# GpSimd's low parts of two weight sets, in halves, each released by VectorE's progress

## The chip, the cores and the metric

The kernel runs on one core of a Trainium2 chip. The metric is the device time of one execution in microseconds (us). Two kernels are compared by the median of several executions each.

## The reference

One decoder layer with a layer norm behind each of its three sublayers; x is 8 x 256 tokens of 512 numbers.

```python
x = layernorm(x + attn(x, w_qkv, w_proj))              # 16 causal heads, quantised projections
x = layernorm(x + long_conv(ctx, ctx, x, ssm, D))      # per head of 8: kv outer products,
                                                       # causal convolution along the tokens, times q
gates = softmax(x @ router_w.T)                        # 8 experts, the two best of each token
routed = sum over the two: g_e * (silu(x @ wg_e) * (x @ wu_e)) @ wd_e      # H = 352
shared = (silu(x @ sg) * (x @ su)) @ sd                # HS = 704
x = layernorm(x + routed + shared)
```

## The kernel before, in words

The attention and the convolution fill the first half of the time. The part that the diff touches begins where the last convolution product is done: the second layer norm, the router's logits, and the first two jobs of the shared expert, interleaved by an order written out by hand for each engine.

The 2048 tokens lie as 16 tiles of 128 in `xs`; a chunk c is two tiles (256 tokens). The shared expert's 704 hidden columns are two sets u of 352. A job multiplies one chunk with one set: gate and up products (`gate_and_up`, L2068) in three blocks f of hidden columns (128, 128, 96), `sil` and `hh` on ScalarE (`gated`), `hr` and `hl` on VectorE (`hidden`), then the down product (`down`, L2101). All products are made of three: every operand a is split into a high part (a copy rounded to the type that TensorE reads, made by ScalarE) and a low part (a minus the high part), and high x high, low x high and high x low are added up. For rows, `xh` is ScalarE's (L1544) and `xl` VectorE's (L1818). For the weight sets 0 and 1 of the shared expert, the high parts `wh` are ScalarE's (L1539) and the low parts `wl` GpSimd's (`low_part`, L1476). Set n has three weights: i = 0 gate and 1 up (128 x 1408 each, that is 4 blocks of 352), i = 2 down (128 x 1024 and, for the last 96 rows, 96 x 512). For all later sets VectorE makes the low parts itself.

The staging buffers `stg` for i = 0, 1, 2 exist once. SP loads the next set into one of them (`gate_up`, `down_weights`) when its low part is done: it waits on the semaphores `wlo_gu` (gate and up) and `wlo_d` (down). TensorE waits on the same semaphores before it uses a weight.

VectorE's order in this part, chunk by chunk: `conv_rows` adds the transposed convolution output to two tiles (`xs<-xs,psum`, L1681); `variance` takes statistics of them (L1687, L1690) and writes `ve` (L1693); GpSimd raises `ve` to the power -1/2 (`rstd_guess`, L1482); `scales2` refines that with five operations on 128 x 2 elements (L1699 to L1703), the last of which raises `shift2_ready`; ScalarE then normalises the tiles (`normalise`, L1550), TensorE transposes them (`turn_tokens`, L1987), ScalarE writes `xh`, VectorE `xl` (`low_rows`). From the fourth chunk on this is one loop whose step is

```python
hidden(*hidden_rows)      # job 0, f = 0, 1, 2, then job 1, f = 0, 1, 2
low_chunk(f + 1)
if f + 4 < NA: conv_rows(f + 4)
if f + 3 < NA: scales2(f + 3)
if f + 4 < NA: variance(f + 4)
```

TensorE's step is `gate_and_up`, the transposes of the next chunk, the router's logits (`logits`, `turn_logits`) and, in three of the six steps, two tiles of convolution output (`turn_conv`, L1976). When all eight chunks have logits, VectorE chooses the experts of each token (`choose`) and places the tokens in slots (`place`); GpSimd then scatters the rows to their slots (32 indirect DMAs, L1502), and the jobs of the routed experts follow, one after another, on TensorE. The other chunks of the shared expert come last, with the third layer norm.

GpSimd runs its instructions in the order of its program. A wait holds up all that stands behind it. Until the scatter that order is: low parts of set 0 and of set 1, with the eight `rstd_guess` between them.

Of the kernel before, what the change touches and what calls it, by code (L numbers as in the profile page):

```python
# [9 lines left out]
F32 = mybir.dt.float32  # L10
# [3 lines left out]
ALU = mybir.AluOpType  # L14
# [4 lines left out]
P = 128  # L19
# [5 lines left out]
def build(nc, A):  # L25
# [4 lines left out]
    KC = C // P  # L30
# [10 lines left out]
    LB = L // P  # L41
    I = N // HK
    E, _, F = A["wg"].shape
    J = 2 * P
    JT = J // P
# [15 lines left out]
    with ExitStack() as ctx:  # L61
        where = [(nc.sbuf_base + 31) // 32 * 32]

        def sb(name, shape, dt=F32):

            size = 4 if dt in (F32, F32R, I32) else 2
            for n in shape[1:]:
                size *= n
            size = (size + 31) // 32 * 32
            where[0] += size  # L70
            assert where[0] <= nc.sbuf_usable_end, (name, where[0])
            return nc.alloc_sbuf_tensor_at(name, shape, dt, offset=where[0] - size)

        def sem(name):
            return ctx.enter_context(nc.semaphore(name))
# [831 lines left out]
        half = sb("half", [P, POOL_SUMS, I, I // 2])  # L907
        quarter = sb("quarter", [P, POOL_SUMS, I, I // 4])
        end_b = where[0]

        E, _, F = A["wg"].shape
        FT = [(f, min(P, F - f)) for f in range(0, F, P)]
        NF = len(FT)
# [3 lines left out]
        stg = [sb("stg_g", [P, KC, F]), sb("stg_u", [P, KC, F]), sb("stg_d", [P, NF, C])]  # L917
# [231 lines left out]
        NA = NT // JT  # L1149
# [6 lines left out]
        wh, wl = [], []  # L1156
# [90 lines left out]
        shift2_ready = sem("shift2_ready")  # L1247
# [20 lines left out]
        wlo_gu = sem("wlo_gu")  # L1268
        whi_d = sem("whi_d")
        wlo_d = sem("wlo_d")  # L1270
# [4 lines left out]
        hl_ready = sem("hl_ready")  # L1275
# [12 lines left out]
        with nc.Block() as block:  # L1288
# [82 lines left out]
            def split_rows(i):  # L1371

                if i < 2:
                    return [(slice(0, P), slice(0, KC))]
                return [(slice(0, P), slice(0, F // P)), (slice(0, F % P), slice(F // P, NF))]
# [94 lines left out]
            @block.gpsimd  # L1470
            def _(pool):

                def low_part(n, i):
                    pool.wait_ge(whi_gu if i < 2 else whi_d, 2 * n + i + 1 if i < 2 else n + 1)
                    for r, k in split_rows(i):
                        ins = nc.gpsimd.tensor_tensor(wl[n][i][r, k, :], stg[i][r, k, :], wh[n][i][r, k, :].bitcast(F32), ALU.subtract)  # L1476
                    ins.then_inc(wlo_gu if i < 2 else wlo_d, 1)

                def rstd_guess(g):
                    part = slice(LG2 * g, LG2 * (g + 1))  # L1480
                    pool.wait_ge(ve2_ready, g + 1)
                    nc.gpsimd.tensor_tensor(g2[:, part], ve2[:, part], mhalf[:, part], ALU.pow).then_inc(g2_ready, 1)  # L1482

                low_part(0, 0)
                rstd_guess(0)
                low_part(0, 1)
                rstd_guess(1)
                rstd_guess(2)
                low_part(0, 2)
                rstd_guess(3)  # L1490
                low_part(1, 0)
                rstd_guess(4)
                low_part(1, 1)
                for g in range(5, NA):
                    rstd_guess(g)
                pool.wait_ge(yT_ps, NT)
                low_part(1, 2)

                pool.wait_ge(slot_ready, 1)
                for t in range(NT):  # L1500
                    for w in range(2):
                        nc.gpsimd.indirect_dma_start(out=xg_rows, out_offset=bass.IndirectOffsetOnAxis(slot_i[:, w, t:t + 1], 0),  # L1502
                                                     in_=xs[:, t, :], in_offset=None).then_inc(s_scat, 16)

                pool.wait_ge(s_y, 16 * RJOBS)

                def fetch(i):
                    c = FO[i]
                    for t in range(JT):
                        for w in range(2):  # L1510
                            nc.gpsimd.indirect_dma_start(out=got[i % 2][:, t, w, :], out_offset=None, in_=yg_rows,  # L1511
                                                         in_offset=bass.IndirectOffsetOnAxis(slot_i[:, w, JT * c + t:JT * c + t + 1], 0))\
                              .then_inc(s_got[i % 2], 16)
                fetch(0)
                fetch(1)
                for i in range(NA):
                    if i + 2 < NA:
                        pool.wait_ge(got_used, i + 1)
                        fetch(i + 2)

                    pool.wait_ge(ve3_ready, i + 1)
                    if i:
                        pool.wait_ge(own_f["m4"], i)
                    nc.gpsimd.tensor_tensor(g3[:], ve3[i % 2][:], mhalf[:, 0:JT], ALU.pow).then_inc(g3_ready, 1)
# [651 lines left out]
```

## Time and profile before

| | |
|---|---|
| median of 3 runs | 1063.37 us (1062.89, 1063.37, 1067.82) |
| profiled execution, its own time | 1061.71 us |
| its span, first to last instruction | 1059.8 us |
| TensorE matmul busy | 943.3 us, 89% of the span |
| VectorE busy | 759.3 us, 72% |
| ScalarE busy | 465.6 us, 44% |
| GpSimd busy | 312.4 us, 29% |

The profile is of one execution. A busy time counts each instruction from its start to its end, waiting for a port or a memory included; waiting on a semaphore is not counted as busy. In the rows, PE is TensorE, DVE VectorE, ACT ScalarE, POOL GpSimd, and SPq the queue from which SP issues its DMAs. L1476 is line 1476 of the kernel; `out<-in` are the names of the tiles, with buffer numbers left out, so that `n` stands for n1 and n2, and `wl_g` for the low part of the gate weights of either set.

### The profile page before, as it was taken

Reading aid. Unit: us, or ns where it says so; the run is one execution under the profiler, and the core shown is the slowest. Engines: PE = TensorE matmul, PEld = TensorE weight load, DVE = VectorE, ACT = ScalarE, POOL = GpSimd, SP = SyncE. Lnnn points to the kernel's source line nnn. Section 1 sums busy time; section 2 is a strip of 40 time slices with the busy share of each in tenths; the row PEclk is TensorE's granted clock in tenths of the full one; section 3 lists DMA queues with packets and bytes.
Section 4 is the critical chain, followed back from the end, with each engine's and each line's share of the span. In section 5 each row is a group of like instructions: output and inputs, shape, how many; then the busy total and the mean of one; then the engine's idle time right before and its main releaser. Section 6 shows DMA issues by size and latency. Waiting matters only on the chain.

```text
span 1059.8 us, 18908 instructions
## 1 busy us (share of the span) xinstructions
PE 943.3 (89%) x6636; PEld 818.7 (77%) x6652; DVE 759.3 (72%) x1511; ACT 465.6 (44%) x747; POOL 312.4 (29%) x469
## 2 busy tenths in 40 slices
PE   0679999998984999999578989999999999999994
PEld 0567777777763877777467989999999999999994
DVE  6675887878655699999897552577667667665666
ACT  1525676656651300000255212466566666662332
POOL 2431233311331477777442056000000000005332
PEclk9959999999996999999789999999999999999998
DMA  8323444335501143434400055477888788845333
GB/s 319 75 58 69 103 101 101 90 92 140 140 1 44 50 128 110 129 112 128 140 28 1 2 208 203 150 244 244 290 264 281 257 261 279 248 161 167 120 120 119
DMA packets 80577, 153.17 MB, mean 145 GB/s; under 512 B 7576, under 2 KB 35352, under 8 KB 80512
## 3 DMA queue, kind: packets, MB, share of 16 engines
q1 hardware_dynamic: 73088, 129.23, 39.6%
q0 software_dynamic: 7424, 23.08, 7.3%
q8 instruction: 41, 0.67, 0.3%
q14 instruction: 24, 0.20, 0.1%
HBM read 98.06 MB, written 33.11 MB: 124 GB/s over the span
## 4 chain that ended last, share of the span: by engine, by line
PE 36%; DVE 8%; POOL 3%; issue 2%; ACT 1%; DMA 1%; POOLq 0%; ACTq 0%
PE psum L2068 19%; PE psum L2101 11%; POOL xg L1502 3%; PE psum L2079 3%; PE psum L1995 2%; DVE hl L1829 1%; DVE stats L1687 1%; DVE xs L1681 1%; DVE xl L1818 1%; PE psum L1987 1%; DVE n L1699 0%; DVE hr L1827 0%; ACT hh L1575 0%; DVE got L1871 0%; ACT xh L1544 0%
## 5 line engine op out<-in xcount | busy, mean ns | idle before, releaser
L1138 PE MATMUL psum<-kv,toep 128*128 128x288 f32 x640 | 155.4, 406 | 0.8 <-ACT cT L1036 0.8
L1138 PEld LDWEIGHTS psum<-kv,toep 128*128 128x128 f32 x640 | 121.6, 190 | 34.5 <-ACT cT L1036 1.0
L1511 POOL DMA_INDIRECT got<-yg,slot_i x32 | 32.6, 1018 | 343.4 <-DMA yg<-yout 301.8
L2068 PE MATMUL psum<-xh,wh_g 128*128 128x256 f32 (+1 forms) x384 | 111.1, 289 | 3.5 <-issue 3.5
L1575 ACT ACTIVATE hh<-hr 128x256 fp32r<-128x256 f32 (+1 forms) x96 | 40.2, 418 | 157.8 <-DVE hr L1827 157.8
L2068 PE MATMUL psum<-xl,wh_u 128*128 128x256 f32 (+1 forms) x384 | 108.7, 283 | 0.0
L2068 PE MATMUL psum<-xh,wh_u 128*128 128x256 f32 (+1 forms) x384 | 108.4, 282 | 0.0
L2068 PE MATMUL psum<-xl,wh_g 128*128 128x256 f32 (+1 forms) x384 | 108.3, 282 | 0.0
L2068 PE MATMUL psum<-xh,wl_u 128*128 128x256 f32 (+1 forms) x384 | 108.2, 282 | 0.0
L2068 PE MATMUL psum<-xh,wl_g 128*128 128x256 f32 (+1 forms) x384 | 107.8, 281 | 0.0
L2101 PE MATMUL psum<-wh_d,hh 128*128 128x512 f32 (+1 forms) x213 | 83.9, 394 | 0.0
L2101 PE MATMUL psum<-wh_d,hl 128*128 128x512 f32 (+1 forms) x213 | 83.8, 393 | 0.0
L2101 PE MATMUL psum<-wl_d,hh 128*128 128x512 f32 (+1 forms) x213 | 83.0, 390 | 0.0
L1829 DVE TENSOR_TENSOR hl<-hr,hh 128x256 fp32r<-128x256 f32 (+1 forms) x96 | 48.8, 508 | 47.5 <-ACT hh L1575 47.5
L570 DVE TENSOR_REDUCE cx<-psum 128x3 f32<-128x384 f32 x128 | 66.2, 554 | 22.3 <-PE psum L762 20.4
L2068 PEld LDWEIGHTS psum<-xh,wh_g 128*128 128x128 f32 (+1 forms) x384 | 69.1, 180 | 5.2 <-issue 4.2
L1043 ACT ACTIVATE kv<-cT 128x256 f32 (+1 forms) x32 | 13.2, 416 | 134.5 <-PE psum L1138 134.4
L2068 PEld LDWEIGHTS psum<-xh,wl_u 128*128 128x128 f32 (+1 forms) x384 | 69.8, 182 | 0.0
L2068 PEld LDWEIGHTS psum<-xl,wh_g 128*128 128x128 f32 (+1 forms) x384 | 69.1, 180 | 0.8
L458 ACT ACTIVATE pt<-psum 128x768 f32<-128x768 f32 x64 | 51.5, 805 | 40.9 <-PE psum L801 40.1
L2068 PEld LDWEIGHTS psum<-xh,wl_g 128*128 128x128 f32 (+1 forms) x384 | 69.5, 181 | 0.0
L2068 PEld LDWEIGHTS psum<-xh,wh_u 128*128 128x128 f32 (+1 forms) x384 | 69.5, 181 | 0.0
(303 smaller groups left out, 2518.5 us busy)
## 6 DMA issues: line engine op xcount, KB each, us to landing
stg_g<-in_wg SPq DMA_DIRECT2D x23, 704.0 KB, 5.5
stg_u<-in_wu SPq DMA_DIRECT2D x23, 704.0 KB, 5.8
stg_d<-in_wd SPq DMA_DIRECT2D x23, 512.0 KB, 4.2
xg<-zero SPq DMA_DIRECT2D x32, 312.0 KB, 3.7
toep<-krow SPq DMA_DIRECT2D x32, 256.0 KB, 3.4
xrow<-xg SPq DMA_DIRECT2D x16, 512.0 KB, 4.9
yg<-yout SPq DMA_DIRECT2D x16, 512.0 KB, 5.7
qst<-hi SPq DMA_DIRECT2D x48, 128.0 KB, 2.4
```

Source lines behind the costliest of these rows:

```text
L458: nc.scalar.activation(pt[:, p % 2], psum[:, s:s + 2, 0:N + P], ACT.Exp, scale=SCALE).then_inc(exp_done, 1)
L570: ins = nc.vector.tensor_reduce(cx[:, :, h], psum[:, 7 - h % 2, 0:N + P].rearrange("p (a n) -> p a n", n=P), X, ALU.max)
L1043: nc.scalar.activation(kv[e][:, :, DIAG:PAIRN], a[:, :, ds(I * h, I)], ACT.Square).then_inc(kv_sq, 1)
L1138: ins = mm(psum[:, 4 * e + lb, :].rearrange("p (b n) -> p b n", n=YROW)[:, :, 0:PAIRN], toep[e][:, d], kv[e][:, mb * B:(mb + 1) * B, :], s ...
L1502: nc.gpsimd.indirect_dma_start(out=xg_rows, out_offset=bass.IndirectOffsetOnAxis(slot_i[:, w, t:t + 1], 0), in_=xs[:, t, :], in_offset=Non ...
L1511: nc.gpsimd.indirect_dma_start(out=got[i % 2][:, t, w, :], out_offset=None, in_=yg_rows, in_offset=bass.IndirectOffsetOnAxis(slot_i[:, w, ...
L1575: nc.scalar.activation(hh[j.e][0:w, f, :], hr[0:w, f, :], ACT.Copy).then_inc(hh_ready, 1)
L1829: tt(hl[j.e][0:w, f, :], hr[0:w, f, :], hh[j.e][0:w, f, :].bitcast(F32), ALU.subtract).then_inc(hl_ready, 1)
L1995: ins = nc.tensor.transpose(psum[:, TR + t, k * P:(k + 1) * P], xrow[r.e][:, t, k * P:(k + 1) * P], ident[:])
L2068: ins = mm(psum[0:w, f, i * J:(i + 1) * J], ww[j.wp][i][:, k, f0:f0 + w], xx[j.xe][:, k, :], start=(k == 0 and ww is wh and xx is xh), sto ...
L2079: ins = mm(psum[:, i, 0:F], xx[j.xe][:, k, 0:P], ww[j.wp][i][:, k, :], start=(k == 0 and ww is wh and xx is xh), stop=(k == KC - 1 and ww ...
L2101: ins = mm(psum[:, DN + t, :], aa[j.e][0:w, f, t * P:(t + 1) * P], ww[j.wp][2][0:w, f, :], start=(f == 0 and aa is hh and ww is wh and (al ...
```

## The change

The low part of a weight is made by two instructions instead of one (for the down weights there were two before): half 0 covers blocks 0 and 1, half 1 blocks 2 and 3 (for the down weights the last 96 rows). The semaphore `wlo_gu` or `wlo_d` is raised behind the second half, so its readers wait for both, as before. The gate weights of set 0 are made as soon as their high part is there. Each other half has one more wait ahead of it: on `shift2_ready`, that is the end of the scales of chunk g (`behind_scales`), or on `hl_ready`, that is the end of the f-th hl (`behind_hidden`, counted over both jobs). The order in GpSimd's program changes with that: the halves and the eight `rstd_guess` alternate so that the two halves of a weight stand apart.

```diff
-                def low_part(n, i):
+                def low_half(n, i, half):
                     pool.wait_ge(whi_gu if i < 2 else whi_d, 2 * n + i + 1 if i < 2 else n + 1)
-                    for r, k in split_rows(i):
-                        ins = nc.gpsimd.tensor_tensor(wl[n][i][r, k, :], stg[i][r, k, :], wh[n][i][r, k, :].bitcast(F32), ALU.subtract)
-                    ins.then_inc(wlo_gu if i < 2 else wlo_d, 1)
+                    k = slice(2 * half, min(2 * half + 2, KC if i < 2 else NF))
+                    r = slice(0, F % P if i == 2 and half else P)
+                    ins = nc.gpsimd.tensor_tensor(wl[n][i][r, k, :], stg[i][r, k, :], wh[n][i][r, k, :].bitcast(F32), ALU.subtract)
+                    if half:
+                        ins.then_inc(wlo_gu if i < 2 else wlo_d, 1)
...
+                def behind_scales(g, n, i, half):
+                    pool.wait_ge(shift2_ready, g + 1)
+                    low_half(n, i, half)
+
+                def behind_hidden(f, n, i, half):
+                    pool.wait_ge(hl_ready, f + 1)
+                    low_half(n, i, half)
+
-                low_part(0, 0)
+                low_half(0, 0, 0)
+                low_half(0, 0, 1)
                 rstd_guess(0)
-                low_part(0, 1)
+                behind_scales(0, 0, 1, 0)
                 rstd_guess(1)
+                behind_scales(1, 0, 1, 1)
                 rstd_guess(2)
-                low_part(0, 2)
+                behind_scales(2, 0, 2, 0)
                 rstd_guess(3)
-                low_part(1, 0)
+                behind_hidden(0, 0, 2, 1)
+                behind_scales(3, 1, 0, 0)
                 rstd_guess(4)
-                low_part(1, 1)
-                for g in range(5, NA):
-                    rstd_guess(g)
+                behind_hidden(1, 1, 0, 1)
+                behind_scales(4, 1, 1, 0)
+                rstd_guess(5)
+                behind_hidden(2, 1, 1, 1)
+                rstd_guess(6)
+                rstd_guess(7)
                 pool.wait_ge(yT_ps, NT)
-                low_part(1, 2)
+                behind_hidden(4, 1, 2, 0)
+                behind_hidden(5, 1, 2, 1)
```

## Rows read from the trace of the kernel before

**Rows 1.** Chain that ended last, 510 to 625 us: start, length, engine, tile, line.

```profile
523.02 2.74 DVE n L1699
...
535.36 1.96 DVE n L1699
537.34 1.23 DVE n L1700
...
541.63 3.37 DVE hl L1829
...
550.74 3.43 DVE hl L1829
...
573.41 2.58 DVE hl L1829
...
617.60 1.13 POOL xg L1502
```

**Rows 2.** GpSimd's timeline, 520 to 660 us: start, length, line, operation.

```profile
518.60 3.20 POOL L1476 TENSOR_TENSOR wl_g<-stg_g,wh_g 128x1408 fp32r<-128x1408 f32 x1 [3.56 <-ACT wh_g L1539]
...
522.58 3.15 POOL L1476 TENSOR_TENSOR wl_u<-stg_u,wh_u 128x1408 fp32r<-128x1408 f32 x1
...
534.90 3.63 POOL L1476 TENSOR_TENSOR wl_d<-stg_d,wh_d 128x1024 fp32r<-128x1024 f32 x2
...
541.56 3.16 POOL L1476 TENSOR_TENSOR wl_g<-stg_g,wh_g 128x1408 fp32r<-128x1408 f32 x1
...
573.32 3.79 POOL L1476 TENSOR_TENSOR wl_d<-stg_d,wh_d 128x1024 fp32r<-128x1024 f32 x2
```

**Rows 3.** GpSimd's groups by shape, 515 to 600 us: busy us, mean ns of one.

```profile
L1476 POOL TENSOR_TENSOR wl_u<-stg_u,wh_u 128x1408 fp32r<-128x1408 f32 x2 | 6.4, 3186 | 0.0
...
L1476 POOL TENSOR_TENSOR wl_d<-stg_d,wh_d 128x1024 fp32r<-128x1024 f32 x2 | 4.8, 2386 | 0.0
L1476 POOL TENSOR_TENSOR wl_d<-stg_d,wh_d 96x512 fp32r<-96x512 f32 x2 | 2.7, 1366 | 0.0
```

**Rows 4.** VectorE's timeline, 505 to 622 us; in brackets the idle time before.

```profile
518.96 0.69 DVE L1681 TENSOR_TENSOR xs<-xs,psum 128x512 f32<-128x512 f32 x1 [0.17 <-PE psum L1976]
...
521.16 0.67 DVE L1693 TENSOR_SCALAR ve<-mv 128x2 f32<-128x2 f32 x1
...
531.20 1.29 DVE L1818 TENSOR_TENSOR xl<-psum,xh 128x512 fp32r<-128x512 f32 x2 [0.93 <-ACT xh L1544]
...
565.75 0.42 DVE L1827 TENSOR_TENSOR hr<-sil,psum 128x256 f32<-128x256 f32 x1
566.65 0.43 DVE L1829 TENSOR_TENSOR hl<-hr,hh 128x256 fp32r<-128x256 f32 x1 [0.48 <-ACT hh L1575]
567.57 1.29 DVE L1818 TENSOR_TENSOR xl<-psum,xh 128x512 fp32r<-128x512 f32 x2 [0.49 <-ACT xh L1544]
...
569.97 0.15 DVE L1699 TENSOR_TENSOR n<-g 128x2 f32<-128x2 f32 x1
...
570.83 1.28 DVE L1687 BATCH_NORM_STATS2 stats<-xs 128x6 f32<-128x512 f32 x2
...
572.42 0.17 DVE L1693 TENSOR_SCALAR ve<-mv 128x2 f32<-128x2 f32 x1
```

**Rows 5.** TensorE's timeline, 505 to 575 us.

```profile
528.15 1.97 PE L1987 MATMUL psum<-ident,xs 128*128 128x128 f32 x8 [5.01 <-ACT xs L1550]
...
562.24 1.09 PE L1987 MATMUL psum<-ident,xs 128*128 128x128 f32 x8
...
566.01 0.36 PE L2068 MATMUL psum<-xh,wh_g 128*128 128x256 f32 x1
...
571.94 0.36 PE L2068 MATMUL psum<-xh,wh_g 128*96 128x256 f32 x1
```

**Rows 6.** ScalarE's timeline, 500 to 622 us.

```profile
569.15 0.38 ACT L1571 ACTIVATE sil<-psum 128x256 f32<-128x256 f32 x1
```

**Rows 7.** DMA issues, 515 to 580 us: KB each, median us from issue to landing.

```profile
stg_u<-in_su SPq DMA_DIRECT2D x1, 704.0 KB, 4.3
```

## Prediction

> **What bounds the kernel now.** I read the chain that ended last first, for the stretch from 510 to 625 us, where the changed GpSimd instructions run. It follows VectorE, with short legs on ScalarE and TensorE, up to the first scatter of GpSimd at 617.60 [rows 1]. Behind that scatter come 31 more, the loads of the gathered rows, and the routed jobs. So every microsecond that VectorE loses here moves the end by one, as long as nothing else becomes later than VectorE.
>
> The reader is to see six odd pieces in that chain: two-element operations (n) of 2.74, 1.96 and 1.23 us, and hl operations of 3.37, 3.43 and 2.58 us [rows 1]. The same operations in other steps take 0.15 (n) and 0.43 us (hl) [rows 4]. The next view is GpSimd's timeline. Each n ends some 0.03 us behind a low part: 523.02 + 2.74 = 525.76 against 522.58 + 3.15 = 525.73, and 537.34 + 1.23 = 538.57 against 534.90 + 3.63 = 538.53. Each hl, which has some 0.4 us of its own to run, ends 0.28 behind one: 545.00 against 541.56 + 3.16 = 544.72, and 575.99 against the first of the two instructions from 573.32, 2.39 us long, at 575.71 [rows 1 to 3]. VectorE gets in between two GpSimd instructions for one operation: n at 535.36 ends at 537.32, just behind the first piece of wl_d (534.90 + 2.39), and the next n waits for the second piece. So a VectorE operation that reads two SBUF tensors waits until the running GpSimd instruction is over.
>
> Not every operation does. The addition of a convolution tile (one input in PSUM) at 518.96 took 0.69 us in the middle of a low part that ran from 518.60 to 521.80, and only the tensor-with-constant ve at 521.16 was stretched, to 0.67 from 0.17, ending 0.03 after that part [rows 2, 4].
>
> **The change part by part.** Twelve halves replace six low parts. What counts is which VectorE operation each half lies beside.
>
> A half's duration is not in the trace. For 1408 elements the row is 3.186 us, for 1024 it is 2.386, for 512 it is 1.366 [rows 3]. The line through the last two gives 1.75 us for 704 elements, the line through the first two 1.72. Half of 3.186 is 1.59, which would need no fixed part at all. I take 1.72; bounds are 1.59 and 1.79. Two pieces in a row took 3.63 against 2.39 + 1.37, so they overlap by 0.13 [rows 2, 3].
> The Trainium skill (GPSIMD Engine Reference, Performance versus the Vector engine) puts a two-input tensor operation at about 2.6 cycles an element at 1.2 GHz, which for 704 elements is an estimate of 1.53 us with no fixed part. The three rows above are not proportional to their sizes, so the rows decide here; by the page's price the sum below would be about 0.7 us larger.
>
> I write S for the start of a statistics pair in VectorE's variance. In the steady step the scales' last operation starts 0.07 before S and lasts 0.16 us, GpSimd starts some 0.07 after a releasing write (low part after wh, guess after ve), and ve starts at S + 1.59 (572.42 - 570.83) and ends 0.17 later [rows 4]. A half released by the scales runs from S + 0.16 to S + 1.88; ve, stalled, then ends at S + 1.91 instead of S + 1.76. So a gate or up half behind the scales costs 0.15 us, and the first half of wl_d (1024 elements, 2.39 us) costs 0.82.
>
> 1. First low part, wl_g of set 0, in two halves with no release: it ends 2 x 1.72 - 0.13 = 3.31 after 518.60 instead of 3.20, and ve with it. Loss 0.11.
> 2. wl_u of set 0 no longer meets n at 522.94. Gain 2.74 - 0.07 (the piece of an unstalled n from its start in the chain) = about 2.66. Its first half stretches the next ve by 0.15, but VectorE then waits for xh anyway (0.93 us of idle before its low rows at 531.20 [rows 4]), so this is hidden. Its second half lies behind the scales and low rows and ends before the next ve.
> 3. wl_d of set 0: the two n's lose 1.96 + 1.23 - 0.25 = 2.94. The first half behind the third scales gives 0.82 back. The second (96 rows, 1.37 us) lies behind the first hl.
> 4. First and second hl of job 0: they lose 3.37 - 0.43 = 2.94 and 3.43 - 0.43 = 3.00. Part goes into a new wait: the low rows that follow need xh, which ScalarE writes after hh, and in the unstalled step they start 0.92 after hl's start (567.57 - 566.65) where a 0.43 us operation would let them start at 0.35 [rows 4]. That is 0.57 back each time, and 0.15 each for the half behind the scales of that step. Net 2.22 and 2.28. The halves behind hl (1.72 us) run beside the low rows and the additions; the next two-input operation, n, starts 2.40 after the low rows [rows 4], long after.
> 5. wl_d of set 1: the hl at 573.41 loses 2.58 - 0.43 = 2.15, of which 0.57 goes into the wait for xh. The first half runs 2.39 us from 0.07 behind hl's end, that is until 2.46; in this step no addition stands between, so n would end at 0.49 + 1.20 + 0.15 = 1.84 behind hl's end. It is stalled by 0.64. Net 0.94. The second half meets no two-input operation.
>
> Sum of the net gains: 2.66 - 0.11 + 2.94 - 0.82 + 2.22 + 2.28 + 0.94 = 10.1 us, all on the path that sets the end.
>
> **What hides the rest.** GpSimd now delivers some parts later, against its readers. The first S falls at 523.9; the stretched ve, the addition (1.20) and the scales (0.95) put the second release at 527.9, and wl_u of set 0 is whole at 529.7 instead of 525.73. TensorE needs it halfway into its first gate-and-up, 1.5 us after the first low rows end (531.20 + 1.29 - 2.55 = 529.9), so at 531.4. The reload of the up staging buffer waits for it in SP's queue and moves by 4 us; 4.3 us to landing [rows 7] put it at 534.0. ScalarE takes it up only after the first hh, which stands just before the hl of 541.63; less the 4.7 gained by then that is 536.9, so the slack is at least 2.9. SP's next load, stg_d, waits for wl_d of set 0, which is whole at about 538.8 against 538.53.
>
> The tight place is wl_u of set 1. A VectorE step without a stall runs from hr at 565.75 to ve at 572.42 and 0.08 more, 6.75 us [rows 4]. The step that starts at 565.75 comes at 556.6 (9.2 gained by then), the one before it at 549.8; its hl ends at 551.1 and the last half behind it at 552.9. TensorE starts the first gate-and-up of job 1 566.01 - 562.24 = 3.77 behind a set of token transposes [rows 5], and those follow low rows that end now at 550.74 + 3.43 + 1.29 = 555.5 and then 9.3 earlier, 546.2. So it starts at 550.0, wants the up weights at 551.5 and waits 1.4 us. This is a new wait. It does not reach VectorE at once: the gate-and-up then ends at 554.4, sil is there by 555.0, and VectorE wants it at 556.6. The next gate-and-up starts at 554.4 + 3.77 = 558.2, the last one 571.94 - 566.01 = 5.93 later [rows 5], at 564.1, and its sil ends 569.15 + 0.38 - 566.01 = 3.52 behind that [rows 5, 6], at 567.6. VectorE wants it one step and one short step (0.90 + 0.92 + 1.20 + 0.64 + 0.86 = 4.52) after 556.6, at 567.8. Slack 0.2: hidden, but barely.
>
> The profiled execution took 1061.7 us, so 1051.6 by this sum. It lies 1.7 under the median of the three runs, 1063.4; less 10.1 that gives 1053.3, and I forecast **1053**. Upwards the gain is open by the bounds of a half (0.11, two of 0.15, 0.82 and 0.64, together at most 1.9) and by the transposes of the first tokens, which took 1.97 us at 528.15 after 5.01 idle and 1.09 at 562.24 [rows 5]: up to 0.9 if the shorter idle leaves them fast. Downwards by 0.07 for each of five places if a half takes 1.79. The likeliest case has the range 1051 to 1055.
>
> **The rivals.**
> *The low rows are locked out too.* They read PSUM and one SBUF tensor, as the addition at 518.96 does, but write another type, and no row shows them beside a low part. If they wait for the half behind hl, three steps lose 1.0, 1.3 and 1.3 us and the fifth some 0.7: 4.3 us, so 1057.6. The addition's normal 0.69 us speaks against it.
> The Trainium skill (SBUF — State Buffer, Who interferes with whom) says that a VectorE instruction with at most one SBUF input, outside the modes that use both ports, does not contend with GpSimd; by that rule this rival falls away.
> *TensorE becomes the bound.* The slack of 0.2 us at the last sil goes if TensorE's wait for wl_u is longer or its steps slower. A lag of 1 us more costs 0.8, 2 us cost 1.8: 1054 to 1055.
> *The halves start late.* All covers end shortly behind the half that they hide. If GpSimd wakes x us later than 0.07, five places lose up to x each; at x = 1 half of the gain is gone and the time is 1058 to 1059. The rows for its starts speak against it.
> *Slower than before: the second up weights arrive late.* Their load starts 4 us later and stands in ScalarE's order before the sil of the second step. It decides from 7.2 us to landing (2.9 of slack over 4.3), and the kernel is slower from 7.2 + 10.1 = 17.3 us on, at 22 us by about 5 us (1068). With 4.3 us and nothing else on the queues then, little speaks for it.
>
> **How the numbers follow.** Chances: forecast 0.76, TensorE 0.08, low rows 0.07, halves late 0.05, weights late 0.04. A run-to-run difference under 0.5% (5.3 us) is about what this measurement cannot tell from no change, so faster means under 1058.0. The first two cases lie under it, the third mostly (0.05 of 0.07), the fourth within: faster 0.89, same 0.07, slower 0.04. For 8 in 10 the range reaches from 1050.5 (the bounds upwards, largely used) to 1057.5, which takes in TensorE's case and most of the low rows'.
>
> **What the profile after would show.** n at 0.15 and hl at 0.43 us everywhere; ve stretched to about 0.3 in three variances and 1.0 in the fourth; n stretched once to 0.8 in the last scales; halves of about 1.7 us; a TensorE wait of about 1.4 us for GpSimd in the middle of job 1's first gate-and-up; the first scatter at 607.5 instead of 617.60, and from there on the same distances to the end. The prediction is wrong if low rows take over 1.3 us, if the scatter moves but the end does not, or if TensorE's idle time before 570 grows beyond 2 us.

## The result, and the profile after

The changed kernel took 1053.27 us (median of 4 runs, 1052.72 to 1054.29); the kernel before, run beside it, 1065.59 us (4 runs, 1062.89 to 1067.86). The ratio on record is 0.9898, with a 95% interval from 0.9878 to 0.9919: about 1% faster. (The two medians alone would give 0.9884, inside that interval.) The forecast was 1053.

The profiled execution after took 1052.9 us and spans 1050.9 us, 8.9 less than before. To see where that comes from I cut both traces at two marks: the first addition of a convolution tile (L1681 before, L1698 after) and the first scatter (L1502, L1519).

| us | before | after |
|---|---|---|
| start of the span to the first addition | 518.11 | 519.25 |
| first addition to first scatter | 99.49 | 89.41 |
| first scatter to the end of the span | 442.2 | 442.2 |

The stretch that holds the change became 10.08 us shorter; all that follows it kept its length. The part ahead of it, which the change does not touch, was 1.14 longer in this execution; in the six profiles of the experiments it is between 518.49 and 520.63. That is why the spans differ by less than the stretch.

VectorE's timeline of the kernel after, in that stretch (start, length, line, operation; in brackets the idle time before):

```profile
522.30 0.80 DVE L1710 TENSOR_SCALAR ve<-mv 128x2 f32<-128x2 f32 x1
...
524.20 0.15 DVE L1716 TENSOR_TENSOR n<-g 128x2 f32<-128x2 f32 x1
...
526.65 0.27 DVE L1710 TENSOR_SCALAR ve<-mv 128x2 f32<-128x2 f32 x1
...
529.81 1.29 DVE L1835 TENSOR_TENSOR xl<-psum,xh 128x512 fp32r<-128x512 f32 x2 [0.84 <-ACT xh L1561]
...
534.75 1.28 DVE L1704 BATCH_NORM_STATS2 stats<-xs 128x6 f32<-128x512 f32 x2
...
536.35 0.99 DVE L1710 TENSOR_SCALAR ve<-mv 128x2 f32<-128x2 f32 x1
...
538.13 0.42 DVE L1846 TENSOR_TENSOR hl<-hr,hh 128x256 fp32r<-128x256 f32 x1 [0.48 <-ACT hh L1592]
539.05 1.29 DVE L1835 TENSOR_TENSOR xl<-psum,xh 128x512 fp32r<-128x512 f32 x2 [0.49 <-ACT xh L1561]
...
567.45 0.86 DVE L1716 TENSOR_TENSOR n<-g 128x2 f32<-128x2 f32 x1
...
569.02 0.42 DVE L1844 TENSOR_TENSOR hr<-sil,psum 96x256 f32<-96x256 f32 x1
```

The long n and hl of [rows 1] are gone. What is left of the stalls stands where a half sticks out of its cover: ve at 536.35 and n at 567.45. GpSimd's timeline of the same kernel:

```profile
519.74 3.33 POOL L1477 TENSOR_TENSOR wl_g<-stg_g,wh_g 128x704 fp32r<-128x704 f32 x2 [3.56 <-ACT wh_g L1556]
...
525.22 1.67 POOL L1477 TENSOR_TENSOR wl_u<-stg_u,wh_u 128x704 fp32r<-128x704 f32 x1 [1.34 <-DVE shift L1720]
...
534.91 2.40 POOL L1477 TENSOR_TENSOR wl_d<-stg_d,wh_d 128x1024 fp32r<-128x1024 f32 x1 [1.36 <-DVE shift L1720]
...
538.64 1.28 POOL L1477 TENSOR_TENSOR wl_d<-stg_d,wh_d 96x512 fp32r<-96x512 f32 x1 [0.54 <-DVE hl L1846]
...
565.89 2.40 POOL L1477 TENSOR_TENSOR wl_d<-stg_d,wh_d 128x1024 fp32r<-128x1024 f32 x1 [0.60 <-issue]
```

Both end with the half beside them: 534.91 + 2.40 = 537.31, and ve ends at 537.34; 565.89 + 2.40 = 568.29, and n ends at 568.31. Beside the first of these halves, the statistics at 534.75 took their usual 1.28 us, and beside the half at 538.64 the low rows at 539.05 took 1.29. The kernel before has such a row too: the second piece of wl_d, which ended at 573.32 + 3.79 = 577.11 [rows 2], did not hold up the low rows beside it:

```profile
575.91 1.27 DVE L1818 TENSOR_TENSOR xl<-psum,xh 128x512 fp32r<-128x512 f32 x2
```

TensorE's timeline, and after it ScalarE's, show the two places that the prediction named as tight:

```profile
526.75 1.97 PE L2004 MATMUL psum<-ident,xs 128*128 128x128 f32 x8 [2.36 <-ACT xs L1567]
...
554.06 0.39 PE L2085 MATMUL psum<-xh,wh_u 128*128 128x256 f32 x1 [1.30 <-POOL wl_u L1477]
```

```profile
568.27 0.38 ACT L1588 ACTIVATE sil<-psum 96x256 f32<-96x256 f32 x1 [0.39 <-PE psum L2085]
```

TensorE waits 1.30 us for the up weights of set 1. The lag is still there at the last sil, which ends at 568.65, 0.37 before VectorE's hr at 569.02 wants it: hidden.

### The profile page after: what moved, and what is told of

Its sections match the earlier page's. It is cut to its first block, busy times and chain, and to the rows that moved or that the text cites. A ratio compares the mean times of both kernels' runs of the same rounds, so it can differ in the third digit from the quotient of the medians.

```text
span 1050.9 us, 18921 instructions
## 1 busy us (share of the span) xinstructions
PE 943.0 (90%) x6636; PEld 818.8 (78%) x6652; DVE 748.2 (71%) x1511; ACT 466.0 (44%) x747; POOL 312.4 (30%) x473
## 4 chain that ended last, share of the span: by engine, by line
PE 36%; DVE 7%; POOL 3%; issue 2%; ACT 2%; DMA 1%; POOLq 0%; ACTq 0%
PE psum L2085 19%; PE psum L2118 11%; POOL xg L1519 3%; PE psum L2096 3%; PE psum L2012 2%; DVE stats L1704 1%; DVE xs L1698 1%; DVE xl L1835 1%; ACT xh L1561 1%; PE psum L2004 1%; DVE hr L1844 0%; ACT hh L1592 0%; DVE got L1888 0%; DVE xs L1893 0%; DMA xrow<-xg 0%
## 5 line engine op out<-in xcount | busy, mean ns | idle before, releaser
L1846 DVE TENSOR_TENSOR hl<-hr,hh 128x256 fp32r<-128x256 f32 (+1 forms) x96 | 40.7, 424 | 47.5 <-ACT hh L1592 47.5
L1588 ACT ACTIVATE sil<-psum 128x256 f32<-128x256 f32 (+1 forms) x96 | 35.8, 373 | 79.5 <-PE psum L2085 78.9
```

The source lines that it names most:

```text
L1588: nc.scalar.activation(sil[0:w, f, :], psum[0:w, f, 0:J], ACT.Silu).then_inc(sil_ready, 1)
L1846: tt(hl[j.e][0:w, f, :], hr[0:w, f, :], hh[j.e][0:w, f, :].bitcast(F32), ALU.subtract).then_inc(hl_ready, 1)
```

## The experiments

In each I read the stretch from first addition to first scatter out of the profile. It repeats better than the whole time: the changed kernel was profiled twice, and its two stretches lie 0.64 us apart, while its whole times spread over 3.7 us in the last experiment. Each other stretch, that of the kernel before too, is of one profile, so differences of some tenths say nothing.

**Halves alone.** Set out from the changed kernel: its halves, in the order of the kernel before, with no release.

```diff
-                behind_scales(0, 0, 1, 0)
+                low_half(0, 1, 0)
+                low_half(0, 1, 1)
                 rstd_guess(1)
-                behind_scales(1, 0, 1, 1)
                 rstd_guess(2)
...
```

> The halves of the change in the old order, with none of its releases. I measure the stretch from the first addition of a convolution tile to the first scatter: 99.5 us before, 89.4 after the change. Theory (the releases carry the gain: a VectorE operation with two SBUF inputs waits for whatever GpSimd instruction runs, so only a hl that meets a first half gets away at half time): the two hl that took 3.4 us take about 1.9, the n operations lose as much as before, since the next one meets the second half; stretch 96.7, time about 2.8 us less than before. Rival (shorter instructions alone are enough): most stalls shrink to a half, stretch under 94.5, time 5 us or more less.

Measured: stretch 96.51, ratio to the kernel before 0.997 (0.9954 to 0.9987). VectorE's timeline of this kernel:

```profile
525.04 1.33 DVE L1716 TENSOR_TENSOR n<-g 128x2 f32<-128x2 f32 x1
526.41 1.59 DVE L1717 TENSOR_TENSOR n<-n,ve 128x2 f32<-128x2 f32 x1
...
543.68 1.88 DVE L1846 TENSOR_TENSOR hl<-hr,hh 128x256 fp32r<-128x256 f32 x1 [0.48 <-ACT hh L1592]
```

The first n slips in between the two halves and the second pays for the other half (1.33 + 1.59 against 2.81 in one before); a hl, with no second such operation right behind it, gets away after 1.88 (3.37 before). The halves alone give 3.0 of the 10.1 us. The theory holds, and the rival, that shorter instructions are enough, falls.

**Releases alone.** Set out from the kernel before: whole low parts, each but the first behind a wait. The places of the waits are chosen for whole parts and are not those of the changed kernel.

```diff
                 rstd_guess(0)
+                pool.wait_ge(shift2_ready, 1)
                 low_part(0, 1)
                 rstd_guess(1)
                 rstd_guess(2)
-                low_part(0, 2)
                 rstd_guess(3)
-                low_part(1, 0)
+                pool.wait_ge(hl_ready, 1)
+                low_part(0, 2)
                 rstd_guess(4)
-                low_part(1, 1)
+                pool.wait_ge(hl_ready, 2)
+                low_part(1, 0)
...
```

> The releases without the halves: whole low parts, up of set 0 behind the first scales, down of set 0 and gate and up of set 1 behind the first, second and third hl, down of set 1 behind the fifth. Theory (what counts is what VectorE does beside them): ve behind the first scales takes about 1.8 us, n behind the first hl loses 0.65, behind the next two 0.25 each, in the last step about 1.9 in two operations; TensorE waits some 2.8 us for the up weights of set 1 instead of 1.3. Stretch about 91, time about 8.6 us less than before. Rival (the halves are what makes the covers fit): 94.5 or more.

Measured: stretch 92.53, ratio 0.9946 (0.9924 to 0.9968). The stalls came as expected: 1.77 us for ve behind the first scales, 0.85, 0.42 and 0.39 for n behind the first three hl, 0.85 and 1.22 in the last scales. But the stretch is 1.5 longer than the 91 expected. TensorE's timeline, and then the windows (stretch and its length; busy us and count of TensorE's products, its weight loads, VectorE, ScalarE, GpSimd; TensorE's granted clock, 1.00 being 2.4 GHz; DMA share and GB/s), show why; one row of VectorE's follows them:

```profile
556.46 0.39 PE L2074 MATMUL psum<-xh,wh_u 128*128 128x256 f32 x1 [2.93 <-POOL wl_u L1476]
...
558.38 1.91 PE L1993 MATMUL psum<-ident,xs 128*128 128x128 f32 x8
```

```profile
553.50:556.40 2.90, 0.03 (x1) 0.00 (x0) 2.76 (x5) 2.90 (x6) 2.90 (x1) 1.00 0.00 0
556.40:558.00 1.60, 1.54 (x11) 1.55 (x12) 1.46 (x7) 0.34 (x1) 0.00 (x1) 0.83 0.00 0
558.00:560.00 2.00, 2.00 (x12) 2.00 (x11) 1.31 (x6) 0.80 (x2) 0.69 (x1) 0.50 0.00 0
```

```profile
561.38 1.29 DVE L1824 TENSOR_TENSOR xl<-psum,xh 128x512 fp32r<-128x512 f32 x2 [1.02 <-ACT xh L1550]
```

After the wait of 2.93 us, with TensorE idle from 553.5 to 556.4, the granted clock fell to 0.5, that is 1.2 GHz, and the token transposes took 1.91 us, against 1.03 for the next set. VectorE then waited 1.02 instead of 0.49 for xh, started one hr 0.23 late, the addition of two convolution tiles 0.60 late and one more hr 0.13 late: together 1.5. I had put TensorE's wait in and not what could follow from it. The rival (94.5 or more) falls: releases in this order carry most of the gain, 7.0 of 10.1. From here to the changed kernel it is 3.1, where the theory had 1.6; the other 1.5 is the slow TensorE behind the long wait. With halves that wait was 1.30 in the profile after, and the clock stayed up behind it; that the long wait is what brought the clock down is not shown.

**GpSimd writes and does not read.** Set out from the kernel before.

```diff
-                        ins = nc.gpsimd.tensor_tensor(wl[n][i][r, k, :], stg[i][r, k, :], wh[n][i][r, k, :].bitcast(F32), ALU.subtract)
+                        ins = nc.gpsimd.memset(wl[n][i][r, k, :].bitcast(F32), 0.0)
```

> The kernel before, in its order, with each low part of sets 0 and 1 replaced by one memset to zero of the same tile, at the same place, behind the same wait. What it leaves out: the products with the low parts of these two weight sets, which are zero. By the rate of the memsets in the trace (1.05 us for 1118 elements) one takes about 1.3 us. Theory (VectorE waits for the reads of the GpSimd instruction): n 0.15 and hl 0.43 everywhere, stretch 87.0 to 87.5. The Trainium skill (SBUF - State Buffer, Who interferes with whom) says that a VectorE instruction with two SBUF inputs contends with a GpSimd instruction that reads SBUF, not with one that only writes it. Rival (any running GpSimd instruction holds VectorE up): n near 1 us, hl near 1.5 us, stretch about 90.3.

Measured: stretch 87.90 (a single run). VectorE's timeline, then GpSimd's:

```profile
523.60 0.15 DVE L1699 TENSOR_TENSOR n<-g 128x2 f32<-128x2 f32 x1
523.79 0.16 DVE L1700 TENSOR_TENSOR n<-n,ve 128x2 f32<-128x2 f32 x1
523.99 0.54 DVE L1701 TENSOR_SCALAR n<-n 128x2 f32<-128x2 f32 x1
...
537.58 0.43 DVE L1829 TENSOR_TENSOR hl<-hr,hh 128x256 fp32r<-128x256 f32 x1 [0.48 <-ACT hh L1575]
```

```profile
523.23 1.28 POOL L1476 MEMSET wl_u<- 128x1408 f32 x1
...
537.49 1.29 POOL L1476 MEMSET wl_g<- 128x1408 f32 x1
```

The operations with two tensor inputs, n and hl, run at their full speed in the middle of a memset. So it is not that GpSimd is busy. What held them up went away with what the memset leaves out, the reading of two tiles and the subtraction; no run here separates these two. The trace agrees with the sentence of the Trainium skill (SBUF — State Buffer, Who interferes with whom) that the expectation names. What I had not expected is the third n: an operation of a tensor with constants waited until the memset was over (523.23 + 1.28 = 524.51, it ends at 524.53), and again at 534.04 (0.66 us). These two stalls, 0.37 and 0.49, are why the stretch is 87.9 and not 87.0 to 87.5. The Trainium skill (SBUF — State Buffer, Who interferes with whom) names this form too: a tensor-with-constant operation can enter a mode that uses both ports, and then contends with GpSimd. By that rule too, the trace agrees: 0.54 and 0.66 us instead of 0.17.

**The last up weights later.** Set out from the changed kernel, with a semaphore of GpSimd's own.

```diff
-                behind_hidden(2, 1, 1, 1)
+                pool.wait_ge(hl_ready, 3)
+                for x in range(2):
+                    nc.gpsimd.memset(wl[1][1][:, 2:4, :].bitcast(F32), 0.0).then_inc(own_p, 1)
+                    pool.wait_ge(own_p, x + 1)
+                low_half(1, 1, 1)
```

> The changed kernel with two memsets of the same 704 elements, each waited for, ahead of the last half of the up weights of set 1, so that it ends about 1.4 us later. Theory (TensorE's new wait of 1.3 us is hidden by 0.37 us of slack at the last sil): TensorE waits about 2.7 us, and the stretch grows by about 1.0, to 90.4. Rival (the lag is absorbed along the way, the slack is larger): 89.4 to 89.6.

Measured: stretch 90.54 (a single run; its first transposes took 1.97 us, as in the profile after, so 89.41 is the stretch to compare). VectorE's timeline, then GpSimd's and TensorE's, then one of TensorE's windows as above:

```profile
554.37 0.38 DVE L1721 TENSOR_TENSOR n<-g 128x2 f32<-128x2 f32 x1
...
569.40 0.42 DVE L1849 TENSOR_TENSOR hr<-sil,psum 96x256 f32<-96x256 f32 x1 [0.86 <-ACT sil L1593]
```

```profile
553.05 1.68 POOL L1478 TENSOR_TENSOR wl_u<-stg_u,wh_u 128x704 fp32r<-128x704 f32 x1
```

```profile
554.79 0.39 PE L2090 MATMUL psum<-xh,wh_u 128*128 128x256 f32 x1 [2.75 <-POOL wl_u L1478]
```

```profile
554.50:557.00 2.50, 2.21 (x19) 2.22 (x20) 2.33 (x9) 0.96 (x3) 0.23 (x1) 1.00 0.00 0
```

The last half started 1.57 us behind hl's end instead of 0.08. TensorE waited 2.75 us for the up weights; the n after the half lost 0.23, and the last hr waited 0.86 for sil: 1.1 together. TensorE's wait grew by 1.45; less the 0.23 that VectorE lost itself and the slack of 0.37 that is 0.85, about what hr waited. So the slack of the profile after is used up and no more, and the rival falls. Here the granted clock stayed at 1.00 after a wait almost as long as the 2.93 us of the releases alone; the runs do not show what makes the difference.

**The halves in another order.** The places where the changed kernel still stalls, filled otherwise.

```diff
                 low_half(0, 0, 0)
-                low_half(0, 0, 1)
                 rstd_guess(0)
-                behind_scales(0, 0, 1, 0)
+                behind_scales(0, 0, 0, 1)
                 rstd_guess(1)
-                behind_scales(1, 0, 1, 1)
+                behind_scales(1, 0, 1, 0)
+                low_half(0, 1, 1)
                 rstd_guess(2)
-                behind_scales(2, 0, 2, 0)
+                behind_scales(2, 1, 0, 0)
                 rstd_guess(3)
-                behind_hidden(0, 0, 2, 1)
-                behind_scales(3, 1, 0, 0)
+                behind_hidden(0, 0, 2, 0)
+                behind_scales(3, 1, 0, 1)
                 rstd_guess(4)
-                behind_hidden(1, 1, 0, 1)
-                behind_scales(4, 1, 1, 0)
+                behind_hidden(1, 0, 2, 1)
+                low_half(1, 1, 0)
+                behind_scales(4, 1, 1, 1)
                 rstd_guess(5)
-                behind_hidden(2, 1, 1, 1)
                 rstd_guess(6)
-                rstd_guess(7)
                 pool.wait_ge(yT_ps, NT)
-                behind_hidden(4, 1, 2, 0)
-                behind_hidden(5, 1, 2, 1)
+                behind_hidden(3, 1, 2, 0)
+                rstd_guess(7)
+                behind_hidden(4, 1, 2, 1)
```

> The same twelve halves in another order, from where the changed kernel still loses time: the second half of the gate weights of set 0 goes behind the first scales, both halves of up behind the second, the 1024-element half of down behind the first hl instead of the third scales, its 96 rows behind the second hl together with the first half of up of set 1, the rest of up behind the fifth scales, and down of set 1 one step earlier. Theory (each stall is the part of a half that sticks out of its cover): ve 0.17 in the first variance instead of 0.80 and about 0.27 in the fourth instead of 0.99, n 0.15 in the last scales instead of 0.86, no wait of TensorE for the up weights; stretch 87.4 against 89.4. Rival (the covers were already as good as they get, another wait comes up, such as ScalarE for a later load): 89 or more. The time should be about 2 us under the changed kernel's, which is near what runs can tell.

Measured: 1050.14 us median, ratio to the kernel before 0.9877 (0.9859 to 0.9895), stretch 87.07. VectorE's timeline, then TensorE's:

```profile
522.31 0.17 DVE L1710 TENSOR_SCALAR ve<-mv 128x2 f32<-128x2 f32 x1
...
531.12 0.69 DVE L1710 TENSOR_SCALAR ve<-mv 128x2 f32<-128x2 f32 x1
...
535.37 0.29 DVE L1710 TENSOR_SCALAR ve<-mv 128x2 f32<-128x2 f32 x1
...
565.82 0.15 DVE L1716 TENSOR_TENSOR n<-g 128x2 f32<-128x2 f32 x1
```

```profile
526.13 1.09 PE L2004 MATMUL psum<-ident,xs 128*128 128x128 f32 x8 [1.81 <-ACT xs L1567]
...
531.84 0.39 PE L2085 MATMUL psum<-xh,wh_u 128*128 128x256 f32 x1 [0.46 <-POOL wl_u L1477]
```

The three named stalls are gone, and so is the wait for the up weights of set 1; a wait of 0.46 for those of set 0 took its place, hidden. Not in the plan were the faster first transposes (1.09 us at a granted clock of 1.00, against 1.97 at 0.50 in the profile after). With them the low rows no longer wait for xh, 0.84 less, and the two halves of up reach the next ve, which takes 0.69 instead of 0.17. These two together give some 0.3; the three stalls are 2.0 of the 2.3 us against the profile after. The rival falls.

**The changed kernel again**, unaltered, on the same chip.

> The changed kernel unaltered, beside the reordered one on the same chip. Theory: stretch 89.4 and the ratio to the kernel before at 0.990 again; the part ahead of the stretch moves by about 1 us from run to run without the change having a share in it.

Measured: 1053.99 us median, ratio 0.991 (0.9893 to 0.9927), stretch 88.77, which is 0.64 under the first profile. TensorE's and VectorE's timelines:

```profile
528.14 1.33 PE L2004 MATMUL psum<-ident,xs 128*128 128x128 f32 x8 [2.06 <-ACT xs L1567]
```

```profile
530.57 1.29 DVE L1835 TENSOR_TENSOR xl<-psum,xh 128x512 fp32r<-128x512 f32 x2 [0.21 <-ACT xh L1561]
```

The same program had its first transposes in 1.33 us instead of 1.97, and VectorE's wait for xh fell by the same 0.63, from 0.84 to 0.21. So this stretch too moves by some tenths from run to run, which the expectation (89.4 again) had not allowed for. The reordered kernel's stretch lies 1.7 to 2.3 under these two, and it is the fastest of those that leave nothing out; in the whole time its interval and this one's overlap by a hair (0.9893 to 0.9895).

## Why the prediction was right, point by point

- **What is locked out, and by what.** Forecast from the ends of the rows, it is shown by the memset run: n and hl go back to 0.15 and 0.43 us when GpSimd's instruction at the same place only writes. The operation of a tensor with constants, ve, waits beside a low part too (0.80 and 0.99 us instead of 0.17), which the sum had counted.
- **A half's duration.** 1.72 was taken from two rows; single halves measured 1.67 to 1.72, the first pair 3.33 against 3.31 worked out. The 1.59 without a fixed part was too low, and so was the estimate of 1.53 from the Trainium skill (GPSIMD Engine Reference, Performance versus the Vector engine).
- **The terms.** Each stands within 0.1 us: ve beside the undelayed pair 0.80 (forecast 0.67 + 0.11), ve behind the scales 0.27 (0.3), the fourth ve 0.99 (1.0), n in the last scales 0.86 (0.8), the new wait for xh 0.49 behind each hl. No large errors cancel: up to the first low rows the gain is 2.53 (forecast 2.55), then 2.10 to the first hr (2.12), 2.27 and 2.32 in the next two steps (2.22 and 2.28) and 0.87 in the last (0.94). The sum was 10.1, the stretch lost 10.08. Of the 0.9 held open for faster first transposes nothing came in the profile after (1.97 us after 2.36 idle), and 0.64 in the second profile of the same kernel. The first scatter was forecast at 607.5 and came at 608.66, 1.14 of which is the later start of the stretch.
- **The stall that goes to TensorE.** A wait of 1.4 was forecast and 1.30 measured, with a slack of 0.37 where 0.2 was worked out. The run with later up weights shows that the slack is real and that short: 1.5 us more of delay cost 1.1. In the releases alone a longer wait also came with a slower clock, which the prediction does not have; in the profile after, the clock was 1.00 behind the wait of 1.30.
- **The rivals.** Low rows beside a half took 1.29 us, so they are not locked out. The prediction says that no row shows them beside a low part, and there it is wrong: in the kernel before, the low rows at 575.91, shown under the result, ran beside the second piece of wl_d and took 1.27 us. That row would have settled this rival beforehand. TensorE did not become the bound, but the run with whole low parts shows that it is near. Halves did start some 0.08 behind their release (538.13 + 0.42 to 538.64). The later load did not show: ScalarE made the high part of the up weights of set 1 in its turn, at 540.59 without idling before it, and no wait was put down to that load.
- **The time.** 1053 against 1053.27. That it fits to 0.3 us is luck of the runs: the medians of the kernel before were between 1063.3 and 1065.6, the part ahead of the stretch moves by up to 2.5 us, and the profiled execution, 1051.6 by the sum, took 1052.9, mostly since its part ahead was 1.14 longer. What was forecast and not luck is the 10.1 us of the stretch.

Halving and releasing are not two halves of the gain: alone they gave 3.0 and 7.0 us of stretch, together 10.1. That they add up so nicely is partly chance, since the releases alone stood at other places and lost 1.5 to a slower TensorE clock.

## What to carry to other kernels

Where VectorE's short operations are now and then many times too long, lay GpSimd's timeline beside VectorE's: if they end with a GpSimd instruction that reads SBUF, it is that instruction's length and place that count. Look at operations with two SBUF inputs (n and hl here) and at those of a tensor with constants (ve). Release such GpSimd instructions from just behind VectorE's last operation of these kinds, cut them so that each ends before the next one, and count the consumer's wait that this delay makes. A cut alone gave 3.0 of the 10.1 us here: a lone operation gains from it, while in a chain of them the next operation meets the next piece.

## What the runs showed of the hardware that was not expected

- An operation of a tensor with constants on 128 x 2 elements waited for a GpSimd memset to end (0.54 and 0.66 us instead of 0.17), while operations with two tensor inputs beside the same memset did not.
- After a wait of 2.93 us TensorE's granted clock fell to 0.5 (1.2 GHz) and the transposes took 1.91 us; after a wait of 2.75 in another run it stayed at 1.00. The same eight transposes of the first tokens took 1.97, 1.33 and 1.09 us after idle times of 2.36, 2.06 and 1.81, at granted clocks of 0.50, 0.77 and 1.00 (means over the stretch in which they ran).
